# A two-layer kernel (graph step, then experts picked per token): expert lists without padding, an extra tile for each pair that begins inside a list, rows stored two steps on

**Profile.** The page is one execution under the profiler, slowest core; times in us unless marked ns, Lnnn a source line. Parts: engine busy times, 40 slices in busy tenths (PEclk is TensorE's granted clock), DMA queues, the critical chain, the costliest instruction groups (busy, mean ns, idle before and its releaser), DMA issues.

```text
span 722.1 us, 24959 instructions
## 1 busy us (share of the span) xinstructions
PE 632.5 (88%) x9138; PEld 598.7 (83%) x9138; DVE 558.0 (77%) x1791; ACT 531.9 (74%) x950; POOL 488.2 (68%) x446
## 2 busy tenths in 40 slices
PE   3767777777756859999999999999999999999996
PEld 2666777767414649999999999999999999999996
DVE  6577777787899967777777777777777777777775
ACT  3978778778766837777777777777777777777773
POOL 8988777878840065777676766767677676777753
PEclk9999999999975579999999999999999999999999
DMA  4255546456509411111121111111111111112210
GB/s 153 78 142 149 160 132 174 131 146 191 188 1 12 5 39 38 47 49 46 45 50 47 48 44 46 46 44 50 45 47 45 49 45 45 50 47 49 35 18 1
DMA packets 55296, 50.13 MB, mean 69 GB/s; under 512 B 23824, under 2 KB 40358, under 8 KB 55190
## 3 DMA queue, kind: packets, MB, share of 16 engines
q1 hardware_dynamic: 44626, 29.63, 19.1%
q0 software_dynamic: 9920, 18.90, 11.3%
q10 hardware_dynamic: 644, 0.12, 0.1%
HBM read 31.57 MB, written 18.81 MB: 70 GB/s over the span
## 4 chain that ended last, share of the span: by engine, by line
PE 66%; issue 9%; DMA 8%; DVE 7%; POOL 6%; ACT 3%; SPq 1%; POOLq 0%; DVEq 0%; ACTq 0%
PE banks L834 59%; DMA x_in<-in_x 5%; PE banks L802 3%; POOL x L485 3%; PE banks L841 2%; DVE stats L912 2%; DMA w_f<-in_w 1%; POOL y L478 1%; PE banks L765 1%; DVE mv L918 1%; SPq L345 1%; DMA gnn_b_col<-in_gnn_b 1%; DVE r_slot L1061 1%; DMA adj_in<-in_adj 1%; DMA tile_row<-token_rows,list_i 1%
## 5 line engine op out<-in xcount | busy, mean ns | idle before, releaser
L1176 DVE TENSOR_TENSOR hid_l<-banks,hid_h 128x1024 f16<-128x1024 f32 x155 | 189.7, 1224 | 93.9 <-ACT banks L682 93.9
L834 PE MATMUL banks<-xh,wts 128*128 128x128 f16 x2480 | 235.2, 220 | 2.3 <-DVE xl L1142 2.3
L680 ACT ACTIVATE hid_h<-banks 128x1024 f16<-128x1024 f32 x155 | 158.6, 1023 | 104.6 <-PE banks L834 104.6
L834 PE MATMUL banks<-wts,hid_h 128*128 x2480 | 233.0, 219 | 0.0
L535 POOL DMA_INDIRECT out<-result,list_i x155 | 157.0, 1013 | 100.9 <-DVE result L1153 100.6
L834 PE MATMUL banks<-wts,hid_l 128*128 x1240 | 223.7, 219 | 0.0
L834 PE MATMUL banks<-xl,wts 128*128 128x128 f16 x1240 | 217.7, 220 | 0.0
L527 POOL DMA_INDIRECT tile_row<-token_rows,list_i x155 | 160.1, 1033 | 83.5 <-issue 83.5
L834 PEld LDWEIGHTS banks<-xh,wts 128*128 x2480 | 198.5, 98 | 2.8 <-DVE xl L1142 2.8
L834 PEld LDWEIGHTS banks<-wts,hid_h 128*128 128x128 f16 x2480 | 190.5, 98 | 1.8
L682 ACT ACTIVATE banks<-banks 128x1024 f32<-128x1024 f32 x155 | 156.2, 1008 | 5.0
(11 more groups left out here) (193 smaller groups left out, 892.4 us busy)
## 6 DMA issues: line engine op xcount, KB each, us to landing
x_in<-in_x SPq DMA_DIRECT2D x32, 256.0 KB, 3.1
adj_in<-in_adj SPq DMA_DIRECT2D x32, 256.0 KB, 3.5
token_rows<-x SPq DMA_DIRECT2D x32, 256.0 KB, 3.4
tile_row<-token_rows,list_i POOLq DMA_INDIRECT x155, 2.7
out<-result,list_i POOLq DMA_INDIRECT x155, 2.3
w_f<-in_w SPq DMA_DIRECT2D x2, 1024.0 KB, 7.3
token_rows<-scales SPq DMA_DIRECT2D x1, 256.0 KB, 26.7
gnn_w_in<-in_gnn_w ACTq DMA_DIRECT2D x1, 64.0 KB, 3.1
```

The lines of the kernel that those rows point to most:

```text
L680: act.activation(hid_h[:, u % 3], z, ACT.Gelu, scale=1.0 / WSCALE).then_inc(hh_ok, 1)
L834: last = pe.matmul(out, stationary, moving, start=start, stop=stop)
L1176: dve.tensor_tensor(hid_l[:, u % 3], z_u, hid_h[:, u % 3], ALU.subtract).then_inc(hl_ok, 1)
```

**Timings so far.**

- time, median of 3 runs: 723.51 us (723.02 to 723.52)
- profiled execution: time, span: 723.87 us, 722.1 us
- busy: TensorE matmul, VectorE, ScalarE, GpSimd: 632.5, 558.0, 531.9, 488.2 us
- mean granted TensorE clock: 0.951 of full speed
- chain that ended last: TensorE, issue, DMA, VectorE, GpSimd: 66%, 9%, 8%, 7%, 6%
- on that chain: line 834 (expert matmuls), load of x: 59%, 5%
- tiles of the third stage; its first and last expert matmul start at: 155; 261.2 us and 716.3 us

**Reference program.**

```python
x = x + _L0_gnn_ref(_layernorm(x), adj, W, b)        # relu(norm_adj @ (x @ W.T + b))
x = x + _L0_ffn_ref(_layernorm(x), Wr, br, ln_g, ln_b, W1, b1, W2, b2)

# _L0_ffn_ref, xt is tokens x 128, 8 experts, hidden 512
probs = softmax(xt @ Wr + br)
top_p, top_idx = top_k(probs, 2)
weights = top_p / top_p.sum(-1)
xn = layernorm(xt); xe = xn * ln_g[e] + ln_b[e]
h = gelu(xe @ W1[e] + b1[e]);  y = h @ W2[e] + b2[e]
out = weights[0] * y[top_idx[0]] + weights[1] * y[top_idx[1]]
```

**Change tried.** Three things change together.

- The lists have no padding. The 16,384 tokens, sorted by pair, are cut into 128 lists of 128. A list may hold tokens of several pairs. Each list goes as one tile through the pair of its first token, and for each of the 27 pairs after the first there is an extra tile, which has the same list but goes through that pair's experts, with weights at fixed addresses. The results of an extra tile are gated per token, so that a token takes only what its own pair gives. If the pair has the same first expert as the pair before it, the extra tile computes only the second expert; six of the 27 compute both.
- There are again 155 tiles: six lists first, then 27 groups of an extra tile and four lists, of which the first is the list that the extra tile belongs to (another list where several pairs begin in one), then 14 lists. GpSimd works out the order on chip. The token rows gain two columns (a mark of the token's first expert, and the number of its pair) for the gates. The first six results are held in SBUF and stored after the last extra tile.
- In the first stage SyncE stores unit t-6 after it loads unit t (STORE = 6), where it stored unit t-4.

```diff
     TW = P
-    LISTS = (TOKENS + PAIRS * (TW - 1)) // TW
-    ROW = D + 4
-    PAD_ROW = TOKENS
+    LISTS = TOKENS // TW
+    EXTRAS = PAIRS - 1
+    HEAD, GROUP, BEFORE = 6, 4, 16
+    TILES = LISTS + EXTRAS
+    ROW = D + 6
+    base_of = [sum(E - 1 - n for n in range(a)) for a in range(E)]
+    pair_of = [(a, b) for a in range(E) for b in range(a + 1, E)]
...
+    tiles = [("main", n) for n in range(HEAD)]
+    for n in range(EXTRAS):
+        tiles += [("extra", n + 1)] + [("main", HEAD + GROUP * n + k) for k in range(GROUP)]
+    tiles += [("main", n) for n in range(HEAD + GROUP * EXTRAS, LISTS)]
+    at_extra = [None] + [tiles.index(("extra", n + 1)) for n in range(EXTRAS)]
+
...
+    def experts_of(u):
+
+        if extra_of(u) is None:
+            return (None, None)
+        a, b = pair_of[extra_of(u)]
+        return (a, b) if base_of[a] == extra_of(u) else (b,)
+
+    def places_of(u):
+
+        return len(experts_of(u))
+
+    def is_gated(u):
+
+        return u < HEAD or extra_of(u) is not None or mixed_of(u) is not None
+
+    def is_stored(u):
+
+        return list_of(u) is not None and u >= HEAD
...
-                if t.active[TURN]:
-                    u, m, r = t.unit(TURN)
+                if t.active[STORE]:
+                    u, m, r = t.unit(STORE)
                     ge(sp, x1_ok, u + 1)
                     sp.dma_start(pick(rows_u, u)[:, :, 0:D], x1[:, r]).then_inc(rows_st[r], 16)
...
+            def order_of_lists():
+
+                group = order[:, HEAD:HEAD + GROUP * EXTRAS].rearrange("p (n k) -> p n k", k=GROUP)
+                plain = EXTRAS * (GROUP - 1)
+                pool.memset(running[:, :, 0:BEFORE], 0.0)
+                pool.tensor_copy(order[:, 0:HEAD], ident[:, 0:HEAD])
+                then(pool.tensor_tensor(ends_list[:, 1:PAIRS - 1], list_at[:, 1:PAIRS - 1], list_at[:, 2:PAIRS],
+                                        ALU.subtract))
+                pool.tensor_scalar(same[:, 2:], ends_list[:, 1:PAIRS - 1], 0.0, None, ALU.is_equal)
+                pool.tensor_scalar(ends_list[:, 1:PAIRS - 1], ends_list[:, 1:PAIRS - 1], 0.0, None, ALU.is_lt)
+                pool.tensor_scalar(valid[:, :], list_at[:, :], float(HEAD * TW), None, ALU.is_ge)
+                pool.tensor_scalar(list_hot[:, :], list_at[:, :], iota_t[:, 0:1], None, ALU.is_equal)
+                then(pool.tensor_scalar(below[:, :], list_at[:, :], iota_t[:, 0:1], None, ALU.is_lt))
+                then(pool.tensor_tensor(valid[:, :], valid[:, :], ends_list[:, :], ALU.mult))
...
+                fold(below, PAIRS)
...
+                pool.tensor_tensor(group[:, :, 0], spare_no[:, 1:], mixed_hot[:, 1:], ALU.add).then_inc(order_ok, 1)
...
+
+            pool.wait_ge(start_ok, 1)
+            pool.wait_ge(consts, CONSTS)
+            order_of_lists()
+            extras_tables()
+
             pool.wait_ge(list_ok, 1)
             pool.wait_ge(wab_st, 16)
-            pool.wait_ge(pad_st, 16)
             rows_left(pool)
-            last_row_at, last_token = pool.to_reg(TOKENS), pool.to_reg(TOKENS - 1)
+            last_token = pool.to_reg(TOKENS - 1)
+
+            def list_at_hand(u):
+
+                if u < HEAD:
+                    return list_i[:, u:u + 1].bitcast(U32)
+                n = extra_of(u) - 1 if extra_of(u) else EXTRAS + list_of(u) - HEAD
+                return rest_i[:, n:n + 1].bitcast(U32)
 
             def gather(u):
-                r, m = u % RING_B, u // RING_B
+                r = u % RING_B
+                if u == HEAD:
+                    pool.wait_ge(rest_ok, 1)
                 ge(pool, res_ok, u - RING_B + 1)
                 pool.indirect_dma_start(
                     tile_row[:, r, :], None, rows[:, :],
-                    bass.IndirectOffsetOnAxis(ap=list_i[:, u:u + 1].bitcast(U32), axis=0),
-                    bounds_check=last_row_at, oob_is_err=False).then_inc(row_ld[r], 16)
-
-            def scatter(u):
-                r, m = u % RING_B, u // RING_B
-                pool.wait_ge(res_ok, u + 1)
+                    bass.IndirectOffsetOnAxis(ap=list_at_hand(u), axis=0),
+                    bounds_check=last_token, oob_is_err=False).then_inc(row_ld[r], 16)
+
+            def to_out(u, row, stored):
                 pool.indirect_dma_start(
-                    out_rows, bass.IndirectOffsetOnAxis(ap=list_i[:, u:u + 1].bitcast(U32), axis=0),
-                    result[:, r, :], None,
-                    bounds_check=last_token, oob_is_err=False).then_inc(out_st[r], 16)
+                    out_rows, bass.IndirectOffsetOnAxis(ap=list_at_hand(u), axis=0),
+                    row, None, bounds_check=last_token, oob_is_err=False).then_inc(stored, 16)
+
+            def sum_so_far(n):
+                if n == 1:
+                    pool.wait_ge(zero_ok, 1)
+                else:
+                    pool.wait_ge(res_ok, at_extra[n - 1] + 1)
+                pool.tensor_scalar(onto[:, n % 2], extra[:, (n - 1) * D:n * D], same[:, n:n + 1], None,
+                                   ALU.mult).then_inc(onto_ok, 1)
 
             for u in range(AHEAD):
                 gather(u)
-            pool.wait_ge(list_ok, 3)
-            for u in range(LISTS):
-                if u + AHEAD < LISTS:
+            sum_so_far(1)
+            for u in range(TILES):
+                n = u - at_extra[EXTRAS] - 4
+                if u + AHEAD < TILES:
                     gather(u + AHEAD)
-                scatter(u)
+                if is_stored(u):
+                    pool.wait_ge(res_ok, u + 1)
+                    to_out(u, result[:, u % RING_B], out_st[u % RING_B])
+                if 0 <= n < HEAD:
+                    pool.wait_ge(held_ok, n + 1)
+                    to_out(n, held[:, n], held_st)
+                if extra_of(u) and extra_of(u) < EXTRAS:
+                    sum_so_far(extra_of(u) + 1)
...
-            for u in range(LISTS):
-                z = banks[:, 2 * (u % 2):2 * (u % 2) + 2, :].rearrange("p n (j t) -> p n j t", t=P)
+            for u in range(TILES):
+                k = places_of(u)
+                z = banks[:, 2 * (u % 2):2 * (u % 2) + k, :].rearrange("p n (j t) -> p n j t", t=P)
                 act.wait_ge(z_ps, u + 1)
                 ge(act, y_ps, u - 2)
-                act.activation(hid_h[:, u % 3], z, ACT.Gelu, scale=1.0 / WSCALE).then_inc(hh_ok, 1)
+                act.activation(hid_h[:, u % 3, 0:k], z, ACT.Gelu, scale=1.0 / WSCALE).then_inc(hh_ok, 1)
                 act.wait_ge(hh_ok, u + 1)
                 act.activation(z, z, ACT.Gelu, scale=1.0 / WSCALE).then_inc(hid_ok, 1)
-                if u + 2 < LISTS:
+                if u == 0:
+                    act.wait_ge(lists_T_ps, 1)
+                    act.activation(list_T[:, :], bank[7][:, 0:P], ACT.Copy).then_inc(lists_T_ok, 1)
...
+            def weight(u, n, place):
+                if list_of(u) is not None:
+                    return weights.of(list_of(u), n, place)
+                return wts[:, experts_of(u)[n], place:place + P]
 
...
-            for u in range(LISTS + 2):
-                if u < LISTS:
+            for u in range(TILES + 2):
+                if u < TILES:
                     pe.wait_ge(xl_ok, u + 1)
                     ge(pe, hl_ok, u - 1)
-                    for n in range(2):
+                    for n in range(places_of(u)):
                         for j in range(HJ):
                             o = banks[:, 2 * (u % 2) + n, j * P:(j + 1) * P]
-                            high = weights.of(u, n, W1H + j * P)
+                            high = weight(u, n, W1H + j * P)
                             mm(o, high, xh[:, u % 3], True, False)
                             mm(o, high, xl[:, u % 3], False, False)
-                            last = mm(o, weights.of(u, n, W1L + j * P), xh[:, u % 3], False, True)
+                            last = mm(o, weight(u, n, W1L + j * P), xh[:, u % 3], False, True)
                     last.then_inc(z_ps, 1)
-                if u + 2 < LISTS:
+                if u == 0:
+                    pe.wait_ge(whole_ok, 2)
+                    pe.transpose(bank[7][:, 0:P], list_f[:, :], ident[:, :]).then_inc(lists_T_ps, 1)
+                if u == 1:
+                    pe.wait_ge(lists_T_ok, 1)
+                    pe.matmul(bank[7][:, P:P + PAIRS], list_T[:, :], list_hot[:, :], start=True, stop=True)
+                    pe.matmul(bank[7][:, P + PAIRS:P + PAIRS + LISTS - HEAD], list_T[:, :], order[:, HEAD:], start=True,
+                              stop=True).then_inc(rest_ps, 1)
+                if u + 2 < TILES:
                     turn(u + 2)
                 if u >= 2:
                     v = u - 2
                     pe.wait_ge(hl_ok, v + 1)
                     ge(pe, res_ok, v - 1)
-                    for n in range(2):
+                    for n in range(places_of(v)):
...
+            def gate(u):
+                r, n = u % RING_B, list_of(u)
```

(174 more changed lines are left out.)

154 lines of the change are left out of this document (107 added, 47 removed).

**Forecast.** The prediction took TensorE's matmuls to bound the third stage and the ring of x loads the first, with GpSimd's pair of operations next. Sum: 723.5 - 26 - 14 = 683.5 us; predicted 684 us, between 671 and 700.

**Outcome.** Change in run time: -5.3%.

The changed kernel takes 685.37 us, the kernel before 723.51 us: ratio 0.9471, 95% interval 0.9455 to 0.9488, that is 38.1 us less. The profiled execution of the changed kernel has a span of 683.7 us at a mean granted clock of 0.947, against 722.1 us at 0.951.

What follows compares the result with a forecast made beforehand.

Steps and rivals of the forecast that it cites:

- The store order: First stage: with SyncE's store two steps on, loads run one unit further ahead and VectorE's wait ends; counted at 14 us.
- the ring of buffers: First stage, x loads: 10.5 us for two units before; shared by three units after the change, it no longer binds.
- a calculated 18 us: First stage: some 26 units at up to 0.7 us each give 18 us, of which 14 us were counted.
- The next limit of that stage: First stage: GpSimd's own pair of operations limits next, 4.54 us between two sums beside a mean of 5.25 us.
- The lists, 30 us before losses: Third stage, TensorE: 21 extra tiles drop 25 of 51 matmuls at 57 ns, all on the path, 30 us.
- The losses beside the extra tiles: Third stage: VectorE's gates and row sum, GpSimd's queue and the seventh gather take 4 us off, leaving -26 us.
- the late seventh gather: Third stage: the seventh gather waits for an order that comes back through TensorE; part of the 4 us taken off.
- The preparation hidden on GpSimd: GpSimd's longer preparation runs beside VectorE's rounds and should stay hidden.
- The way in which the kernel would have ended slower: GpSimd's queue, third stage: 1.6 us per indirect transfer adds some 10 us; without first-stage gain 734 us; slower 0.05.

**Why the prediction was right in its time, and which step missed.**

The forecast was 684 us between 671 and 700, with 26 us gained in the third stage and 14 us in the first. The kernel went from 723.51 to 685.37 us. Two causes carry it: the store order in the first stage (18.6 us come back when it alone is undone), and 21 extra tiles that need only one expert's matmuls in the third (25.0 us come back when they compute both experts).

**The store order, forecast -14 us: the cause right, the size a little low.** SyncE works through its program in order. Before, it stood at the store of unit t-4, which needs the newest x1, with the load of the next unit behind it, though that load's buffer comes free one unit earlier; VectorE then waited up to 2.9 us for x. The last x1 sum now ends 15.5 us earlier. With the store moved alone in the kernel before, by one step, the kernel took 707.35 us, 16.1 us less, though the store was still issued just ahead of the load; by two steps it took 707.14 us. So the gain comes from the unit that the store waits for, one step has all of it, and the load going ahead of the store in the queue is worth nothing that was measured. With the store put back in the changed kernel the time was 703.94 us, 18.6 us more. The prediction saw that the load would run further ahead, but it reckoned with two units in the ring of buffers before and three after, and that is not in the trace: there a load follows the sum five units back, and then six. Its 14 us were a judgement below a calculated 18 us. The Trainium skill, "Trainium Architecture — The Big Picture", section "Inside one NeuronCore", says that each engine has its own instruction stream and meets the others only through semaphores; the trace agrees: the 31 waits of SyncE for a GpSimd sum stood before its stores (126.5 us in all), and in the changed kernel 26 stand before its loads (93.9 us).

**The next limit of that stage: the size right, its owner wrong in part.** The prediction took 4.54 us per unit from an undisturbed pair of sums and put it down to GpSimd's own two operations. The sums do follow at 4.55 us, and GpSimd is the busiest engine, 89.8 of 100 us. But its two operations take 4.1 us a unit in that window (63.0 us in 22 of the first, and 1.27 us for the sum), and it waits 21 times for VectorE, 9.8 us in all. The chain that ended last goes through ScalarE (33.8% in its scaling of x, 100 to 125 us) and TensorE in that stretch, and ScalarE is busy 87.7 us. Which of the two would have to shrink was not tried.

**The lists, 30 us before losses: right, 29.4 us.** TensorE was busy without a pause in the third stage, 57 ns an instruction, and the number of tiles stayed at 155; 21 of them lack 25 of 51 matmuls. With both experts computed in all extra tiles the kernel took 710.41 us, 25.0 us more, and TensorE was back at 5268 matmuls in 300 us against 5267 in the kernel before. So the gain is matmuls left out. The new lists by themselves gain nothing, for 128 lists and 27 extra tiles are as many as 155 padded lists: with full extra tiles the kernel is 3.3 us slower than the kernel before with only the store moved two steps (707.14 us), and most of that is the 2 us at the end that are told below. The spacing of expert matmuls is 56 ns; the 57 ns of the prediction are a mean that includes one transposition per tile and made the term 0.6 us too large. The Trainium skill, "TensorE: Matmul & The Clock Gate", section "Wait — 56ns, not 53.3ns?", gives a measured 55 to 56 ns between matmuls of 128 columns at 2.4 GHz. The trace agrees: at a granted clock of 1.00 (300 to 600 us), matmuls at 412.11, 412.16, 412.22 and 412.27 us, three steps in 0.17 us.

**The losses beside the extra tiles, forecast 4 us: the size near, the reason wrong.** This is the step that failed. The prediction charged VectorE's gates and row sums, GpSimd's queue and the late seventh gather. Between its first and last expert matmul the kernel gained 24.2 of 29.4 us, so about 5 us were lost, but mostly not there. The trace has 27 gaps of up to 0.2 us, 3.8 us in all, inside second layers of a tile, where TensorE waits for no other engine; 18 of them stand at a register load of 0.33 us in TensorE's own program, which reads the numbers of the next experts, and the other nine just ahead of one. When only the lead of this register work was changed, with the programs of VectorE and GpSimd as they were, the kernel took 683.75 us with more lead (18 uses of a weight instead of 12) and 681.79 us with less (6 uses), 3.6 us under the changed kernel, and the gaps moved with the register loads or went. At most the other 1.3 us can be the prediction's losses. The seventh gather did wait, 6.0 us for its list, but the kernel whose extra tiles all compute both experts takes 455.3 us from first to last expert matmul, 0.2 us more than the kernel before. Why the same register load costs nothing there is open.

**The preparation hidden on GpSimd: right.** It worked on the order and the tables until 228.8 us and then stood idle for 8.9 us until the first list was ready. The stretch from the last sum to the first expert matmul went from 76.4 to 75.7 us.

**Not foreseen: 2 us at the end.** From the last expert matmul to the end of the span it is 7.8 us instead of 5.8 us; the kernel with full extra tiles shows 7.8 us too, the kernel before with only the store moved 5.8 us. It belongs to the new lists, not to the short tiles. In the traces it stands in the `DRAIN` instruction with which GpSimd's program ends: this starts 1.0 us after the last expert matmul in both kernels, and lasts 6.5 us where it lasted 4.6 us. What makes it longer was not tried. And the store order is worth more beside the new lists (18.6 us) than without them (16.3 us); in the traces the difference stands between the last sum and the first expert matmul, and its reason was not looked for.

The way in which the kernel would have ended slower, at 734 us, asked for 1.6 us an indirect transfer in GpSimd's queue. They stayed at 1.0 us and 0.3 us of issue, and GpSimd had idle time before its scatters.

**What to carry to other kernels.**

In an engine's queue of loads and stores, look at what each entry waits for, not only at its buffer: a store that needs the newest result holds back a load whose buffer has long been free, and a ring of six then works as a ring of five. Where TensorE never rests, count matmuls, not padding: a new tiling pays by the matmuls that it leaves out, here 21 half tiles. Where a tile becomes shorter than its neighbours, look for gaps between matmuls that no semaphore explains, and for the register loads in that engine's own program, before charging the helper engines.

**What the runs showed of the hardware.**

A register load from SBUF in TensorE's program took 0.33 us (median 332 ns of 64), and the weight load behind it started only when it was done. Inside second layers this was free while all tiles had 51 instructions (5268 matmuls in 300 us with full extra tiles), and left gaps of up to 0.2 us between matmuls beside tiles with 26. With the lead cut from 12 to 6 uses 3.6 us came back, with 18 uses 1.6 us: the place of the load among the matmuls counted, and more lead was not the better place. GpSimd's indirect transfers kept 1.0 us of busy time and 0.3 us of issue in both kernels.
